# Two-layer transformer on one core: sort three batches instead of two for the mixture of experts, and sort the first two while attention still runs

**Profile.** One profiled execution on the slowest core, in us unless ns is written; L12 is line 12 of the kernel. 1 busy time (PEld: TensorE's weight loads), 2 busy tenths in 40 slices (PEclk: granted clock), 3 DMA queues, 4 the chain that ended last, 5 costly groups with the idle time before them and its releaser, 6 DMA issues.

```text
span 1140.0 us, 26306 instructions
## 1 busy us (share of the span) xinstructions
PE 1047.8 (92%) x9641; PEld 506.4 (44%) x9641; DVE 878.4 (77%) x1353; ACT 761.4 (67%) x1413; POOL 508.8 (45%) x858
## 2 busy tenths in 40 slices
PE   4689599999999999999999999999999988988996
PEld 2334133433344343443344343444334426668875
DVE  7788679988898888888998989998989706433244
ACT  3138468877778878787877878787887773234521
POOL 3416242225365326562635644644523563373273
PEclk9669889999999999999999999999999999898999
DMA  4412721111111211121111211121111000015222
GB/s 118 134 59 58 223 72 40 37 30 30 30 30 58 58 30 30 30 91 32 46 34 30 86 29 30 30 57 57 30 35 26 2 1 1 24 52 140 65 52 79
DMA packets 49172, 59.64 MB, mean 52 GB/s; under 512 B 10467, under 2 KB 28131, under 8 KB 48995
## 3 DMA queue, kind: packets, MB, share of 16 engines
q1 hardware_dynamic: 46130, 53.03, 16.2%
q0 software_dynamic: 2048, 4.20, 1.3%
q10 hardware_dynamic: 864, 0.74, 0.4%
HBM read 38.01 MB, written 22.02 MB: 53 GB/s over the span
## 4 chain that ended last, share of the span: by engine, by line
PE 70%; DVE 9%; ACT 6%; issue 5%; DMA 3%; POOL 3%; SPq 2%; ACTq 1%; POOLq 0%; DVEq 0%
PE psum L685 22%; PE psum L662 14%; PE psum L630 10%; DVE block_max L1312 4%; PE psum L627 4%; ACT probs L970 4%; PE psum L821 3%; PE psum L648 3%; PE psum L705 3%; PE psum L716 2%; PE psum L830 2%; PE psum L695 2%; POOL x_sorted L1271 2%; PE psum L884 2%; PE psum L871 2%
## 5 line engine op out<-in xcount | busy, mean ns | idle before, releaser
L970 ACT ACTIVATE probs<-psum 128x512 f32<-128x512 f32 x1152 | 615.0, 603 | 200.1 <-PE psum L662 198.6
L1312 DVE TENSOR_REDUCE block_max<-psum 128x8 f32<-128x1024 f32 x576 | 673.7, 1218 | 79.6 <-PE psum L630 75.2
L662 PE MATMUL psum<-q_rows,k_rows 50*128 50x512 bf16 (+3 forms) x1536 | 326.3, 329 | 22.0 <-DMA q_rows<-shift_t 13.9
L685 PE MATMUL psum<-probs,vg 128*32 128x512 f32 (+3 forms) x3072 | 326.4, 502 | 6.1 <-ACT out_t L1003 3.8
L630 PE MATMUL psum<-k_rows,q_rows 48*128 48x128 bf16 (+2 forms) x2560 | 266.3, 266 | 11.8 <-DVE block_max L1312 8.6
L1208 POOL TENSOR_SCALAR_AFFINE_SELECT probs<-probs 128x512 f32<-128x512 f32 (+1 forms) x320 | 172.7, 545 | 225.2 <-ACT probs L970 216.4
L662 PEld LDWEIGHTS psum<-q_rows,k_rows 50*128 50x128 bf16 x1536 | 105.1, 94 | 188.0 <-ACT probs L970 134.7
L630 PEld LDWEIGHTS psum<-k_rows,q_rows 48*128 48x128 bf16 x2560 | 119.1, 95 | 148.0 <-DVE block_max L1312 55.0
L685 PEld LDWEIGHTS psum<-probs,vg 128*32 128x32 f32 x3072 | 63.4, 108 | 109.4 <-issue 76.5
L1188 POOL CAST shift<-low 128x32 bf16<-128x32 f32 x32 | 6.7, 209 | 235.9 <-DVE low L1321 235.9
L1073 ACT ACTIVATE probs<-psum 128x1024 f32<-128x1024 f32 x32 | 32.7, 1024 | 75.2 <-PE psum L821 75.2
(11 more groups left out here) (159 smaller groups left out, 864.4 us busy)
## 6 DMA issues: line engine op xcount, KB each, us to landing
k_rows<-k_split SPq DMA_DIRECT2D x378, 32.0 KB
q_rows<-q_split SPq DMA_DIRECT2D x63, 96.0 KB
q_split<-parts SPq DMA_DIRECT2D x21, 256.0 KB
k_split<-parts SPq DMA_DIRECT2D x21, 256.0 KB
q_rows<-q_split SPq DMA_DIRECT2D x63, 64.0 KB
q_rows<-x_sorted SPq DMA_DIRECT2D x4, 512.0 KB, 6.6
out<-x SPq DMA_DIRECT2D x4, 512.0 KB, 4.0
q_rows<-q_split SPq DMA_DIRECT2D x63, 32.0 KB
```

The lines of the kernel that those rows point to most:

```text
L662: done = nc.tensor.matmul(m.psum[:, bank, col:col + w], m.k_rows[rows_of(e, True), buf, pair, kb * P:(kb + 1) * P], m.q_rows[rows_of(e, Tr ...
L685: done = nc.tensor.matmul(m.psum[32 * hh:32 * hh + 32, OUT_BANK, q0 % BANK:q0 % BANK + w], m.vg[:, n % 2, kb, hh, :], m.probs[:, (n * len( ...
L970: nc.scalar.activation(out, m.psum[rows, UNIT_AT[number % UNIT_DEPTH], 0:columns], function, **more).then_inc(bank_read, 1)
L1312: nc.vector.tensor_reduce(out, blocks, axis=AX.X, op=ALU.max).then_inc(ring_read, 1)
```

**Old kernel.**

| what | before |
| --- | --- |
| time, median of 3 runs | 1140.07 us (1139.12 to 1143.2) |
| the profiled execution | 1141.76 us |
| its span | 1140.0 us |
| PE, DVE, ACT, POOL busy | 92%, 77%, 67%, 45% |
| mean granted TensorE clock | 0.959 of full |
| DMA | 59.64 MB in 49172 packets |

**Reference program.**

```python
x = x + attention_0(layernorm(x))     # causal, 16 heads of 8, W_qkv and W_out
x = x + circulant_ffn(layernorm(x))   # real(ifft(fft(x) @ w_freq)) + bias
x = x + attention_1(layernorm(x))     # causal, 16 heads of 8, Wq, Wk, Wv per head, Wu, bu
x = x + moe(layernorm(x))
# moe(xt), xt (4096, 128):
g = gelu(xt @ wg1 + bg1); logits = g @ wg2            # 32, then 8 experts
probs = softmax(logits); top_vals, top_idx = top_k(probs, 2)
gates = zeros.at[token, top_idx].set(top_vals)
h = gelu(einsum('nd,edh->enh', xt, w_in))             # hidden 256 per expert
o = einsum('enh,ehd->end', h, w_out)
y = einsum('ne,end->nd', gates, o)
```

**Patch.**

- Batches 0 and 1 are one sorted set (16 tiles of tokens, 10 chunks), batch 2 is a second one (8 tiles, 6 chunks). Only batch 3 stays dense. So 16 chunks and one dense batch replace 10 chunks and two dense batches.
- For batches 0 and 1 the gate, the picking of two experts, the ranks, the slots, the normalised rows and their scatter are steps of `ORDER`, between attention's groups. Picking takes maxima and equalities instead of comparisons of all pairs of experts; ranks are bf16 matmuls. The same steps for batch 2 lie in the last groups, its rows and scatter after them.
- A tile's w_in comes by a DMA from the input in DRAM, three buffers deep, instead of a copy by GpSimd. Outputs have four buffers instead of one for each chunk.
- The normalisation, turning and gate of batch 3 are done between the chunks (after chunks 0 to 8).
- Most of the 22 strings of `LINES` are written anew for the moved steps (not shown), and buffers are laid out anew.

```diff
@@ -45,17 +45,32 @@
-FIRST_SORTED, SORTED = 1, 2
+SETS = ((0, 2), (2, 1))
 PICKS = 2
-SORT_T = SORTED * TT
 CHUNK = 4
-CHUNKS = (SORT_T * PICKS + E - 1 + CHUNK - 1) // CHUNK
-SLOT_TILES = CHUNKS * CHUNK
+SET_TILES = [n * TT for _, n in SETS]
+SET_CHUNKS = [(PICKS * n + E - 1 + CHUNK - 1) // CHUNK for n in SET_TILES]
+CHUNK_SET = [k for k, n in enumerate(SET_CHUNKS) for _ in range(n)]
+CHUNKS = len(CHUNK_SET)
+CHUNK_IN_SET = [c for n in SET_CHUNKS for c in range(n)]
 LOADS = CHUNKS // 2
-C_BEFORE, C_ONES, C_IOTA, C_ALL = C_END + np.cumsum([0, P, P, SLOT_TILES])
-BACK = ((0, 3), (3, 6), (6, 9), (9, 12), (12, 15), (15, 16))
-DENSE = (0, B - 1)
+LOAD_SET = [CHUNK_SET[2 * n] for n in range(LOADS)]
+FIRST_SCATTERS = 4
+OUT_BUFFERS = 4
+IN_BUFFERS = 3
+C_BEFORE, C_ONES, C_DESC, C_IOTA, C_ALL = C_END + np.cumsum([0, P // 2, P // 2, E, CHUNK * SET_CHUNKS[0]])
+BACK = ((0, 3), (3, 6), (6, 9), (9, 12), (12, 15), (15, 16), (16, 19), (19, 22), (22, 24))
+JOIN_AFTER = ((0, 1), (2,), (3,), (4,), (5, 6), (7,), (8,), ())
+LATE_AT = {4: 0, 5: 1, 6: 2, 7: 3}
+TURNS = [("chunk", 0), ("chunk", 1)]
+for _c in range(CHUNKS):
+    TURNS += [("chunk", _c + 2)] if _c + 2 < CHUNKS else []
+    TURNS += [("late", LATE_AT[_c])] if _c in LATE_AT else []
+TURN_NUMBER = {x: n for n, x in enumerate(TURNS)}
...
+def routing(k):
+    return [("gate", k), ("logits", k), ("pick", k, 0), ("pick", k, 1), ("pick", k, 2), ("gexp", k), ("pick", k, 3), ("ranks", k),
+            ("route", k, 0), ("route", k, 1), ("route", k, 2), ("route", k, 3)]
 def steps_between():
     steps = []
     for b in range(B):
         steps += preparation(0, b)
     for b in range(B):
         steps += mixing(0, b) + [("bias", 1, b), ("ffn", b)] + preparation(1, b)
-    for b in range(B - 1):
-        steps += mixing(1, b)
-    last = mixing(1, B - 1)[:-2]
-    steps += [("gate", 0), ("gate", 1)] + last[:2] + [("logits", 0), ("logits", 1)] + last[2:]
-    return steps
+    steps += mixing(1, 0) + mixing(1, 1) + routing(0) + [("normed", 0, n) for n in range(SET_TILES[0] // 4)]
+    scatters, third = [("scatter", 0, t) for t in range(SET_TILES[0])], mixing(1, 2)
+    steps += scatters[:FIRST_SCATTERS] + third[:3] + scatters[FIRST_SCATTERS:] + third[3:] + routing(1)
+    return steps + mixing(1, B - 1)[:3]
...
+CLEARED_AT = ((9, 10), (13, 14))
+LOAD_SECOND = 6
...
+def store_sorted(sp, m, c):
+    r, buffer = m.sets[CHUNK_SET[c]], c % OUT_BUFFERS
+    to_slot = r.y_sorted.rearrange("(n t p) d -> n p t d", t=CHUNK, p=P)[CHUNK_IN_SET[c]]
+    sp.wait_ge(m.out_moved, c + 1)
+    sp.dma_start(to_slot, m.sorted_out[buffer].rearrange("p (t d) -> p t d", d=D)).then_inc(m.out_sorted[buffer], 16)
...
-            sp.wait_ge(bank_filled, past(UNIT_AT_ORDER["unit", GROUPS_ALL - 1, NU - 1] + 1))
-            sp.wait_ge(ring_filled, past(len(RING)))
-            sp.wait_ge(m.scattered, 16 * SORT_T * PICKS)
-            by_slot = m.x_sorted.rearrange("(n t p) d -> n p t d", t=2 * CHUNK, p=P)
-            for n in range(LOADS):
-                sp.dma_start(m.sorted[n].rearrange("p (t d) -> p t d", d=D), by_slot[n]).then_inc(m.sorted_loaded[n], 16)
+            def load_sorted(n):
+                k = LOAD_SET[n]
+                by_slot = m.sets[k].x_sorted.rearrange("(n t p) d -> n p t d", t=2 * CHUNK, p=P)
+                sp.dma_start(m.sorted[n].rearrange("p (t d) -> p t d", d=D), by_slot[n - LOAD_SET.index(k)]).then_inc(m.sorted_loaded[n], 16)
+            def load_in(c):
+                k = CHUNK_SET[c]
+                sp.wait_ge(m.tiles_known, k + 1)
+                for t in range(CHUNK):
+                    at = CHUNK_IN_SET[c] * CHUNK + t
+                    e = sp.value_load(m.sets[k].tile_expert[:, at:at + 1], min_val=0, max_val=E - 1)
+                    sp.dma_start(m.tile_in[c % IN_BUFFERS][:, t, :],
+                                 dram["L1_ffn_w_in"][bass.DynSlice(e, 1), :, :].rearrange("e d h -> d (e h)")).then_inc(m.tile_in_loaded[c % IN_BUFFERS], 16)
             def store_batch(b):
                 sp.dma_start(out.rearrange("b (t p) d -> b p t d", p=P)[b],
                              m.x[:, :, :].rearrange("p (b t) d -> p b t d", b=B)[:, b]).then_inc(out_stored, 16)
-            sp.wait_ge(mixed, past(E))
-            store_batch(0)
-            to_slot = m.y_sorted.rearrange("(n t p) d -> n p t d", t=CHUNK, p=P)
+            sp.wait_ge(m.scattered[0], 16 * PICKS * SET_TILES[0])
+            for n in range(SET_CHUNKS[0] // 2):
+                if n % 2 == 0:
+                    sp.wait_ge(bank_filled, past(UNIT_AT_ORDER["unit", GROUPS_ALL - GROUPS + n // 2, NU - 1] + 1))
+                load_sorted(n)
+            for c in range(IN_BUFFERS):
+                if c < 2:
+                    sp.wait_ge(ring_filled, past(RING_NUMBER["out", GROUPS_ALL - 2 + c] + 1))
+                else:
+                    sp.wait_ge(values_done, past(NB * GROUPS_ALL))
+                load_in(c)
             for c in range(CHUNKS):
-                sp.wait_ge(m.out_moved, c + 1)
-                sp.dma_start(to_slot[c], m.sorted_out[c].rearrange("p (t d) -> p t d", d=D)).then_inc(m.out_sorted, 16)
-            for b in range(SORTED):
+                if c + IN_BUFFERS < CHUNKS:
+                    sp.wait_ge(m.sorted_made, c + 1)
+                    load_in(c + IN_BUFFERS)
+                if c > 0:
+                    store_sorted(sp, m, c - 1)
+                if c == LOAD_SECOND:
+                    sp.wait_ge(m.scattered[1], 16 * PICKS * SET_TILES[1])
+                    sp.wait_ge(bank_filled, past(UNIT_AT_ORDER["unit", GROUPS_ALL - 1, NU - 1] + 1))
+                    sp.wait_ge(m.turned, 2)
+                    for n in range(SET_CHUNKS[0] // 2, LOADS):
+                        load_sorted(n)
+            store_sorted(sp, m, CHUNKS - 1)
+            for b in range(B - 1):
                 last = next(n for n, (_, end) in enumerate(BACK) if end >= (b + 1) * TT)
                 sp.wait_ge(m.joined, PICKS * (last + 1))
-                store_batch(FIRST_SORTED + b)
...
+            def ranks(item):
+                r = m.sets[item[1]]
+                stand(pe, r.picked_made, 0, m.passed)
+                bank = unit_bank(item)
+                n = r.n
+                made = m.psum[:, bank, 0:(n + 1) * E].rearrange("p (t e) -> p t e", e=E)
+                picked = r.picked.rearrange("p (t e) -> p t e", e=E)
+                nc.tensor.matmul(m.psum[:, bank, 0:n * E], m.earlier, r.picked, start=True, stop=False)
+                nc.tensor.matmul(m.psum[:, bank, n * E:(n + 1) * E], m.ones, r.picked[:, (n - 1) * E:n * E], start=False, stop=False)
+                for t in range(n - 1):
+                    done = nc.tensor.matmul(made[:, t + 1:n + 1, :], m.ones, picked[:, t:t + 1, :].broadcast_to([P, n - t, E]),
+                                            start=False, stop=(t == n - 2))
+                done.then_inc(bank_filled, 1)
...
                 pe.wait_ge(m.turn_moved, c + 1)
-                pe.wait_ge(m.tile_in_made, CHUNK * (c + 1))
+                pe.wait_ge(m.tile_in_loaded[c % IN_BUFFERS], 16 * CHUNK * (c // IN_BUFFERS + 1))
...
             sorted_turn(0)
             sorted_turn(1)
+            pe.wait_ge(out_copied, past(2 * GROUPS_ALL))
             sorted_hidden(0)
+            pe.wait_ge(ring_read, past(len(RING)))
             for c in range(CHUNKS):
                 if c + 1 < CHUNKS:
-                    if c == 0:
-                        pe.wait_ge(mixed, past(E))
                     sorted_hidden(c + 1)
                 if c + 2 < CHUNKS:
                     sorted_turn(c + 2)
+                if c in LATE_AT:
+                    late_step(LATE_AT[c])
                 if c == CHUNKS - 1:
                     pe.wait_ge(m.turn_moved, CHUNKS)
-                    pe.wait_ge(m.sorted_gelu, CHUNKS)
+                    pe.wait_ge(m.sorted_gelu, CHUNKS - 1)
                     for j in range(HJ):
-                        hidden_half(1, 0, j)
...
+            def norm_rows(r, tiles):
+                for t in tiles:
+                    n = r.first + t
+                    nc.gpsimd.tensor_scalar(r.rows[:, t, :], m.x[:, n, :], m.mv[:, n, 0:1], m.rstd[:, n:n + 1],
+                                            ALU.subtract, ALU.mult).then_inc(r.rows_made, 1)
+            def scatter(k, t):
+                r = m.sets[k]
+                for pick in range(PICKS):
+                    at = pick * r.n + t
+                    nc.gpsimd.indirect_dma_start(r.x_sorted, bass.IndirectOffsetOnAxis(ap=r.index[:, at:at + 1], axis=0), r.rows[:, t, :], None,
+                                                 bounds_check=r.tiles_all * P - 1, oob_is_err=False).then_inc(m.scattered[k], 16)
...
                     done.then_inc(normalised, 1)
+                elif kind == "normed":
+                    r = m.sets[0]
+                    if item[2] == 0:
+                        pool.wait_ge(split_done, past(len(SPLIT_NUMBER)))
```

(193 more changed lines are left out.)

472 lines of the change are left out of this document (209 added, 263 removed).

**Forecast.** The prediction took the kernel to be bound by TensorE after attention. Its sum was 1140 - 81.5 + 24.1 + 4 + 7 + 2 = 1095.6, so 1095 us, 8 times in 10 between 1081 and 1115.

**After the run.** Change in run time: -3.0%.

The kernel after takes 1106.68 us (median of 4 runs, 1106.36 to 1107.15), the kernel before 1139.95 us (median of 4). The ratio is 0.9703, 95% interval 0.9684 to 0.9723: 33 us less, where 45 us were forecast. The profiled execution of the kernel before lies 1.8 us above its median, so the two spans differ by 35.3 us.

The account below looks back on a forecast made before the run.

Parts of the forecast that it names:

- The main cause: After attention: the dense pass of batch 0 and the wait for sorted rows go, 81.5 us; six more chunks add 24.1.
- The pace of the chunks: After attention: a chunk costs 4.01 us as in the kernel before, so six more cost 24.1 us.
- 2 us on a nearly full DMA: In the chunks: 196 GB/s asked, against 172 GB/s at a DMA share of 0.64, adds 2 us.
- its strongest way to end not faster: One queue's register loads pace chunks at 6.5 us, 40 us over 16; routing costs attention 20; about 1142 us; slower 0.03.
- its own 4 us for the steps of batch 3: Between chunks: batch 3's gate steps and stalls of VectorE's normalisation, estimated from eight transposes at 1.94 us, add 4 us.
- The limit named in its place: In the chunks: DMA traffic of 196 GB/s, before read-backs and gathers, is not far from full; 2 us added.
- The gathers: At the end: GpSimd's 48 gathers start after chunk 10 and fit beside six chunks and the dense pass.
- 7 us on VectorE's and GpSimd's routing work: In attention: some 50 small VectorE operations, and 16 rows and 32 scatters on GpSimd, add 7 us.
- most of it fits into gaps: In attention: most routing work on VectorE and GpSimd, the latter over 32 us, fits into gaps; 7 us put on it.
- the stated range: Whole kernel: between 1081 and 1115 us, 8 times in 10, around a forecast of 1095 us.

**Why the prediction was right or wrong.**

**The main cause was right.** The kernel after is 33 us faster (1106.68 against 1139.95 us) because the end of the program lost more work than it got. The prediction took the pass of batch 0 through all eight experts and the wait for the sorted rows off, and put six chunks in. The 81.5 us of the kernel before (949.06 to 1030.59) are gone: TensorE was busy for 68.4 of them, and its last wait there, for the sorted rows, took 8.2. Six more chunks came in, 24.1 us at the old 4.01 us each. From the last mixing of attention to the steady dense pass of batch 3 the time fell from 130.9 to 87.2 us, by 43.7. No run takes the dense pass out alone; that the saving is this one is read from the two traces, whose stretches add up. That the wait stays away hangs on the scatter lying between attention's groups: with the rows and the scatter of batches 0 and 1 put behind attention and nothing else changed, the kernel took 1169.01 us (one run), and TensorE waited 52.4 us for the first sorted rows.

**The pace of the chunks was sized wrong.** The prediction kept 4.01 us for each chunk and put 2 us on a nearly full DMA; it named the queue of SyncE, which issues the weights' DMAs with a register load each, only in its strongest way to end not faster, at 6.5 us a chunk (the 1142 us it gave for that leave out its own 4 us for the steps of batch 3). The queue did set the pace, in a milder form: a register load, register arithmetic and an issue for each of four tiles and one store came to 5.26 us from chunk to chunk, and the time from the first chunk's hidden matmuls to the first dense ones was 79.1 us for 16 chunks (960.69 to 1039.80). With the expert of each tile fixed, and so no register load, but the same bytes moved, that time was 65.3 us, a chunk took 4.01 us and the kernel 1093.67 us, 13.0 less. That is more than the whole gap between the 1095 us forecast and the 1106.68 measured; the other misses nearly cancel. The Trainium skill, "DMA: Bandwidth & Descriptors", section "Issuing engines are not separate DMA queues", says that issuing from several engines saves only the sequencer's time of issue, usually small beside the transfer. The trace has the case where that time rules: the transfers fitted (0.64 of the DMA engines), the issues did not (5.26 us a chunk against the 4.01 of TensorE).

**The limit named in its place was the wrong one.** The prediction argued that the DMA engines were not far from full, as the chunks ask for 196 GB/s and the trace had 172 GB/s at a share of 0.64. The DMA engines moved 218 GB/s at 0.74 in the run with the fixed expert, and TensorE was busy for 61.99 of 62 us.

**Batch 3's steps between the chunks were rated somewhat too dear.** The prediction put 4 us on its gate and normalisation, starting from eight transposes that took 1.94 us. Those ran at half clock, right after TensorE's wait of 8.2 us; the same eight took 0.87 us at full clock in the kernel after. In the run with the fixed expert the gate and turning of batch 3 add 0.44, 0.44, 0.98 and 0.99 us, 2.9 us in all, to TensorE's chain, and VectorE's normalisation made it wait for nothing. The first hidden matmuls, which ran at half clock before (16 in 3.79 us, against 32 in 3.82 us after), gave part of that back.

**The gathers fitted, as predicted.** GpSimd's 48 gathers ran from 1027.5 to 1090.4 us, beside the last chunks and the dense pass, whose last matmul ended at 1098.9.

**Attention's own growth came near the forecast size, for other reasons.** The prediction put 7 us on VectorE's and GpSimd's routing work. Measured, the last mixing ended 11.2 us later (958.73 against 947.56 us). Attention runs as 32 groups, 0 to 31, and one time mark in each splits the 11.2 us into four terms:

- -9.1 us up to group 11: the fills of x_sorted (2.6 MB written to the buffer of the sorted rows in DRAM) no longer stand in front of small transfers that TensorE waits for, at 126 to 144 us. The kernel before with only these fills issued later took 1131.62 us, 8.3 less, and led by 8.0 us at group 11; the other 1.1 us are within what the mark varies. The prediction did not see this.
- +21.1 us from group 11 to 31: the new order of the steps. The kernel before in this order, with empty places for the routing steps, took 1157.34 us, 17.4 more, and needed 21.1 us more here. 20.8 of them arise up to group 22, where TensorE now has 18.0 us more to do. The prediction took the order to be free.
- +3.3 us from group 11 to 31: the routing work itself, the kernel after against that kernel over the same groups. Its GpSimd part (44 us of rows and scatters) costs 0.5 us, as the run with the scatter behind attention shows.
- -4.2 us from group 31 to the last mixing (40.0 us, against 44.2). The order alone gives 6.8 us back here (37.4 us), since steps were moved forward; the routing work takes 2.6. TensorE's granted clock was also lower here in the kernel after, 0.87 on average against 0.95 with the order alone, and how much of the 2.6 us is due to that was not tried.

Taken up to the last mixing, the order costs 14.3 us and the routing work 5.9. So the step "most of it fits into gaps" was right, and 7 us was near. That the whole growth came near 7 us as well is luck: the prediction had neither the order nor the fills.

**A term left out at the end.** From the steady dense pass to the end the kernel after needs 58.7 us instead of 61.5, 2.8 less. The dense pass itself takes the same 52.9 us in both; from its last matmul to the end it is 5.8 us instead of 8.6. The kernel before still had joins, the adding of gathered outputs, beside and behind the last expert's tokens (at 1129.99 and 1133.76 us) and started two of its stores to the output only at 1134.5; in the kernel after the joins are done before the last expert's tokens.

The four terms give 11.2; with -43.7 and -2.8 that is -35.3 us, the difference of the two profiled spans. The sum of the prediction had -44.4: -51.4 for the stretch that fell by 43.7, +7 for attention and nothing for the end. The forecast total held because the unseen gain of the fills and the shorter end covered part of the two missed costs, the order and the queue; that the time lies within the stated range is in part luck.

**What to carry to other kernels.**

When copies of small tiles are turned into DMAs, count the instructions of the queue that issues them, register loads included, against the pace of the engine they feed: here 5.26 us per chunk against 4.01. When steps are moved in a hand-made order of an attention pipeline, time the order alone with empty steps; here it cost 14.3 us up to the end of attention, and the moved work 5.9. And large transfers without a hurry are worth moving away from small ones on which a matmul waits: 8.3 us here for one edit.

**What the runs showed of the hardware.**

- A load of one register from memory took SyncE 271 ns (263 to 496), the register arithmetic behind it 152 ns and a DMA issue with a computed address 338 ns; with gaps a tile came to about 1.1 us. Without the load, an issue took 432 ns (median) and four took 1.8 us.
- GpSimd's indirect DMAs, 32 at 0.99 us, and 16 rows at 0.79 us, between masks on which TensorE waits, cost 0.5 us in all.
- After TensorE had stood idle for 52.4 us, its granted clock over the next 15 us was 0.57, the lower level of 1.2 GHz for most of them, and 16 hidden matmuls took 3.42 us where the next 16 took 2.02. The kernel before has the same after its wait of 8.2 us for the sorted rows, whose eight turns took 1.94 us; the kernel after turns the same eight in 0.87 us and keeps the clock at 1.00 through the chunks. Below are the windows of the run with the scatter behind attention, over the wait and behind it:

```profile
957.00:1009.00 52.00, 0.38 (x4) 0.18 (x2) 1.22 (x1) 3.78 (x7) 41.63 (x47) 0.53 0.16 52
1009.00:1024.00 15.00, 6.19 (x31) 5.69 (x32) 1.38 (x2) 1.60 (x3) 11.24 (x12) 0.57 0.92 252
```
